# One token-layout projection, rows by transposition, block-diagonal queries and DMA-placed maxima in a 16-head attention

## The edit

The three projections and the scale become one matmul of 400 columns for each half of the tokens (`wall`), with tokens in the partitions. ScalarE and VectorE split q and k there into high and low parts (`qrow`, `krow`, 32 columns a head), and PE turns them to rows with 16 transpositions for each sequence. The queries instead of the keys are made block diagonal (`qD`), by eight DMAs of 32 partitions for each sequence in place of GpSimd's 16 copies. The maxima are transposed eight heads at a time, and 16 DMAs of one row of 1 KB each write them into `qD`, in place of the additions on VectorE. All 24 DMAs are issued by SP in a fixed order. The scores now take one matmul of 512 columns for each of 16 units, the maxima two of 256. Copies of v and of the residual move to GpSimd.

```diff
@@ -935,189 +935,174 @@
...
+        wall = sb("wall", [P, WIDTH])
+        wo, wgate, gb = sb("wo", [P, D]), sb("wgate", [P, D]), sb("gb", [P, 1])
+        sw, swq = sb("sw", [P, H, HD]), sb("swq", [P, H, HD])
+        xn, xT, th, qs = sb("xn", [P, R, D]), sb("xT", [P, seq]), sb("th", [P, R, H]), sb("qs", [P, R, H, HD])
+        qrow, krow = sb("qrow", [P, R, H, ROWS]), sb("krow", [P, R, H, ROWS])
+        qT = [sb(f"qT{i}", [P, NG // 2, seq], F32R) for i in range(2)]
+        qD = [sb(f"qD{i}", [P, NG, HG, seq], F32R) for i in range(2)]
+        kT = [sb(f"kT{i}", [P, NG, seq], F32R) for i in range(2)]
+        vnew = sb("vnew", [P, R, D])
         va = [sb(f"va{i}", [P, R, H, ROWS]) for i in range(2)]
+        nmax = sb("nmax", [P, R, H])
+        mrow = [sb(f"mrow{i}", [HH, seq], F32R) for i in range(2)]
+        probs = [sb(f"probs{i}", [P, 2, seq]) for i in range(PB)]
...
+            def bands(t, half):
+                sp.wait_ge(s["qT_ready"], 2 * t + half + 1)
+                after(sp, s["scores_done"], H * (t - 2) + HH * (half + 1) if t >= 2 else 0)
+                f = slice(2 * half, 2 * half + 2)
+                for i in range(HG):
+                    band = slice(ROWS * i, ROWS * (i + 1))
+                    sp.dma_start(qD[t % 2][band, f, i, :].bitcast(F32), qT[half][band, :, :].bitcast(F32)).then_inc(s[f"qD_loaded{half}"], 16)
+            def max_rows(t, half):
+                sp.wait_ge(s["mrow_ready"], 2 * t + half + 1)
+                for j in range(HH):
+                    g, i = 2 * half + j // HG, j % HG
+                    row = ROWS * i + MAXROW
+                    sp.dma_start(qD[t % 2][row:row + 1, g, i, :].bitcast(F32), mrow[half][j:j + 1, :].bitcast(F32)).then_inc(s[f"max_loaded{half}"], 16)
+            sp.wait_ge(s["rows_zeroed"], 3)
+            for t in range(-2, n):
+                if 0 <= t + 1 < n:
+                    bands(t + 1, 1)
+                if t >= 0:
+                    max_rows(t, 1)
+                if t + 2 < n:
+                    bands(t + 2, 0)
+                if 0 <= t + 1 < n:
+                    max_rows(t + 1, 0)
...
-                for g in range(NG if pre else 0):
-                    pool.wait_ge(s["kw_ready"], 2 * (t + 2) + g // 2 + 1)
-                    after(pool, s["exp_done"], t * H + HG * (g + 1) if cur else 0)
+                if nxt:
+                    pool.wait_ge(s["v_ready"], t + 2)
+                    after(pool, s["av_done"], H * t)
                     pool.sem_inc(s["pturn"], 1)
-                    for i in range(HG):
-                        m = pool.tensor_copy(keysD[par][ROWS * i:ROWS * (i + 1), g, i, :],
-                                             kw[par][ROWS * i:ROWS * (i + 1), g, :])
-                    m.then_inc(s["keys_ready"], 1)
...
+                    pool.tensor_copy(va[1 - par][:, :, :, 0:HD],
+                                     vnew[:].rearrange("p r (h d) -> p r h d", h=H)).then_inc(s["va_ready"], 1)
+                if pre:
+                    pool.wait_ge(s["xn_ready"], t + 3)
+                    pool.sem_inc(s["pturn"], 1)
+                    pool.tensor_copy(Y[:, bass.ds((t + 2) * R, R), 0:D], xn[:]).then_inc(s["y_formed"], 1)
...
+            def scores(t, par, u):
+                g, pair, kt, k = u // HG, u // 2 % 2, u % 2, t * H + u
+                if u == 0:
+                    pe.wait_ge(s["max_loaded0"], ROW_DMAS * (t + 1))
+                if u == HH:
+                    pe.wait_ge(s["max_loaded1"], ROW_DMAS * (t + 1))
+                after(pe, s["exp_done"], k - 1)
+                pe.matmul(p2[u % 2][:], kT[par][:, g, kt * P:(kt + 1) * P], qD[par][:, g, 2 * pair:2 * pair + 2, :],
+                          start=True, stop=True).then_inc(s["scores_done"], 1)
+            def form_max(t, par, h):
+                g, i, half = h // HG, h % HG, h // HH
+                if h % HH == 0:
+                    pe.wait_ge(s[f"qD_loaded{half}"], BAND_DMAS * (t + 1))
+                    pe.wait_ge(s["kT_ready"], 2 * t + half + 1)
+                after(pe, s["nmax_done"], t * H + h - 1)
                 for r in range(R):
+                    m = pe.matmul(p1[h % 2][:, r, :], qD[par][:, g, i, r * P:(r + 1) * P], kT[par][:, g, :],
                                   start=True, stop=True)
+                m.then_inc(s["smax_done"], 1)
+            def turn_rows(half):
+                for r in range(R):
+                    for g in range(2):
+                        f = slice((2 * half + g) * HG, (2 * half + g + 1) * HG)
+                        o = slice(g * seq + r * P, g * seq + (r + 1) * P)
+                        pe.transpose(pA[:, 0, o], krow[:, r, f, :], K.ident[:])
+                        m = pe.transpose(pA[:, 1, o], qrow[:, r, f, :], K.ident[:])
+                m.then_inc(s["kq_turned"], 1)
+            def turn_max(t, half):
+                pe.wait_ge(s["nmax_done"], H * t + HH * (half + 1))
+                for r in range(R):
+                    m = pe.transpose(pC[0:HH, r * P:(r + 1) * P], nmax[:, r, HH * half:HH * (half + 1)], K.ident[:])
+                m.then_inc(s["nmax_turned"], 1)
...
+                    if b == 0:
+                        if prev:
+                            weigh(t - 1, 1 - par, NG - 1)
+                        if nxt:
+                            pe.wait_ge(s["kT_ready"], 2 * (t + 1) + 1)
+                            pe.wait_ge(s["qT_ready"], 2 * (t + 1) + 1)
+                            if prev:
+                                after(pe, s["y_written"], t - 1)
+                            turn_rows(1)
+                    if b == 2 and cur:
+                        after(pe, s["on_ready"], 2 * (t - 1) + 1 if prev else 0)
+                        turn_max(t, 1)
...
+                    if b == 5 and pre:
+                        pe.wait_ge(s["xT_ready"], t + 3)
+                        if nxt:
+                            pe.wait_ge(s["qT_ready"], 2 * (t + 1) + 2)
+                        for r in range(R):
+                            m = pe.matmul(pA[:, r, 0:WIDTH], xT[:, r * P:(r + 1) * P], wall[:], start=True, stop=True)
+                        m.then_inc(s["proj_done"], 1)
...
+                    if b == 8 and pre:
+                        pe.wait_ge(s["qlo_ready"], t + 3)
+                        pe.wait_ge(s["klo_ready"], t + 3)
+                        turn_rows(0)
+                    if b == 10 and nxt:
+                        if prev:
+                            pe.wait_ge(s["tg_ready"], t)
...
+                    if b == 1 and nxt:
+                        act.wait_ge(s["kq_turned"], 2 * (t + 1) + 2)
+                        act.copy(kT[1 - par][:, NG // 2:NG, :], pA[:, 0, :]).then_inc(s["kT_ready"], 1)
+                    if b == 2 and cur:
+                        act.wait_ge(s["nmax_turned"], 2 * t + 2)
+                        after(act, s["max_loaded1"], ROW_DMAS * t)
+                        act.copy(mrow[1][:], pC[0:HH, 0:seq]).then_inc(s["mrow_ready"], 1)
...
+                    if b == 5 and pre:
+                        act.wait_ge(s["proj_done"], t + 3)
+                        after(act, s["qs_ready"], t + 2)
+                        act.activation(th[:], pA[:, :, ZC:ZC + H], ACT.Tanh, scale=0.5)
+                        after(act, s["kq_turned"], 2 * (t + 2))
+                        for r in range(R):
+                            act.copy(krow[:, r, :, 0:2 * HD].rearrange("p h (k d) -> p h k d", k=2).bitcast(F32R),
+                                     pA[:, r, KC:KC + D].rearrange("p (h a d) -> p h a d", h=H, a=1).to_broadcast([P, H, 2, HD]))
+                        after(act, s["va_ready"], t + 2)
+                        act.copy(vnew[:], pA[:, :, VC:VC + D]).then_inc(s["v_ready"], 1)
+                    if b == 6 and pre:
+                        act.wait_ge(s["qs_ready"], t + 3)
+                        act.copy(twice(qrow, 2), qs[:].rearrange("p r (h a) d -> p (r h) a d", a=1).to_broadcast([P, R * H, 2, HD])).then_inc(s["qhi_ready"], 1)
...
+            def low(to, x, high):
+                return v.tensor_tensor(to, x, high, ALU.subtract)
+            def maxima(t, h):
+                v.wait_ge(s["smax_done"], t * H + h + 1)
+                if h % HH == 0:
+                    after(v, s["nmax_turned"], 2 * (t - 1) + h // HH + 1)
+                v.tensor_reduce(nmax[:, :, h], p1[h % 2][:], AX.X, ALU.max, negate=True).then_inc(s["nmax_done"], 1)
+            def queries_turned(t, half):
+                v.wait_ge(s["kq_turned"], 2 * t + half + 1)
+                after(v, s[f"qD_loaded{half}"], BAND_DMAS * t)
+                v.tensor_copy(qT[half][:].rearrange("p g q -> p (g q)"), pA[:, 1, :]).then_inc(s["qT_ready"], 1)
...
+                    if b == 5 and pre:
+                        v.wait_ge(s["v_ready"], t + 3)
+                        after(v, s["qhi_ready"], t + 2)
+                        v.scalar_tensor_tensor(qs[:], th[:, :, :, None].to_broadcast([P, R, H, HD]), 1.0,
```

(281 more changed lines are left out.)

149 lines of the change are left out of this document (18 added, 131 removed).

## The program it belongs to

```python
def _L1_ffn_ref(src, q_w, k_w, v_w, out_w, gate_w, gate_b, scale_w, ...):
    b, s, d = src.shape              # 32, 256, 128
    h = scale_w.shape[0]             # 16 heads of hd = 8 features
    q = (src @ q_w).reshape(b, s, h, hd).transpose(0, 2, 1, 3)
    k = (src @ k_w).reshape(b, s, h, hd).transpose(0, 2, 1, 3)
    v = (src @ v_w).reshape(b, s, h, hd).transpose(0, 2, 1, 3)
    scores = jnp.einsum('bhqd,bhkd->bhqk', q, k) / np.float32(np.sqrt(hd))
    scale = jax.nn.sigmoid(jnp.einsum('bhsd,hd->bhs', q, scale_w)) * 2.0
    scores = scores * scale[..., None]
    aw = jax.nn.softmax(scores, axis=-1)
    out = jnp.einsum('bhqk,bhkd->bhqd', aw, v).transpose(0, 2, 1, 3).reshape(b, s, d)
    gate = jax.nn.sigmoid(out @ gate_w + gate_b)
    attn = out * gate @ out_w
    x = _ln(src + attn, n1_g, n1_b)
    ...                              # then the experts

x = x + 0.5 * _L1_ffn_ref(_layernorm(x, axis=-1), ...)   # g1
x = x + _L1_attn_ref(_layernorm(x, axis=-1), ...)
x = x + 0.5 * _L1_ffn_ref(_layernorm(x, axis=-1), ...)   # g2
```

## The kernel as it stood

| | |
|---|---|
| median time | 4224.56 us |
| profiled execution, its own time | 4227.21 us |
| its span in the trace | 4225.5 us |
| mean granted TensorE clock | 0.903 |
| PE busy | 3403.3 us (81%) |
| DVE (VectorE) busy | 3079.4 us (73%) |
| ACT (ScalarE) busy | 1801.1 us (43%) |
| POOL (GpSimd) busy | 783.2 us (19%) |
| attention g1a, its first to last score matmul | 1538.9 to 2314.6 us |

### Profiler output for the unedited kernel

One profiled execution on the slowest core, in us unless ns is written; L12 is line 12 of the kernel. 1 busy time (PEld: TensorE's weight loads), 2 busy tenths in 40 slices (PEclk: granted clock), 3 DMA queues, 4 the chain that ended last, 5 costly groups with the idle time before them and its releaser, 6 DMA issues. The chain is left out here.

```text
span 4225.5 us, 68270 instructions
## 1 busy us (share of the span) xinstructions
PE 3403.3 (81%) x18859; PEld 2407.4 (57%) x18859; DVE 3079.4 (73%) x8379; ACT 1801.1 (43%) x3493; POOL 783.2 (19%) x1386
## 2 busy tenths in 40 slices
PE   5999998989999968888888467166588898895590
PEld 3666665556666646666666445144366666665360
DVE  5777776667777768888886645799688888786367
ACT  2333333533333335555555344211255555554362
POOL 0000000000000023222321534000222222223450
PEclk8999998999999979999999578588799999995695
DMA  4333331033333300000000121000000000001212
GB/s 126 110 113 114 111 110 42 0 97 109 111 113 114 103 4 1 0 0 0 0 0 1 55 61 59 28 0 0 4 1 0 0 0 0 0 1 46 59 54 80
DMA packets 155523, 193.20 MB, mean 46 GB/s; under 512 B 27178, under 2 KB 81138, under 8 KB 155378
## 3 DMA queue, kind: packets, MB, share of 16 engines
q1 hardware_dynamic: 144034, 170.96, 13.3%
q0 software_dynamic: 9216, 19.19, 1.3%
q10 hardware_dynamic: 2128, 1.37, 0.1%
HBM read 165.40 MB, written 26.00 MB: 45 GB/s over the span
## 5 line engine op out<-in xcount | busy, mean ns | idle before, releaser
L452 ACT ACTIVATE silu_f<-pg_f 128x512 f32<-128x512 f32 x512 | 306.4, 598 | 727.2 <-PE pg_f L387 726.6
L478 DVE TENSOR_TENSOR gated_f<-silu_f,pu_f 128x512 f32<-128x512 f32 x512 | 350.4, 684 | 278.5 <-PE pu_f L387 198.1
L436 PE MATMUL po_f<-hid_f,wd 128*128 128x512 f32 x1024 | 523.5, 593 | 1.0 <-DVE hid_f L486 0.8
L1305 DVE TENSOR_REDUCE nmax_g1a<-p_g1a 128x2 f32<-128x512 f32 x512 | 349.4, 683 | 113.1 <-PE p_g1a L1037 108.7
L1305 DVE TENSOR_REDUCE nmax_g2a<-p_g2a 128x2 f32<-128x512 f32 x512 | 349.2, 683 | 112.6 <-PE p_g2a L1037 108.2
L486 DVE TENSOR_TENSOR hid_f<-gated_f,wide_f 128x512 f32<-128x512 f32 x512 | 354.4, 692 | 42.3 <-DVE biased_f L535 7.7
L385 PE MATMUL pg_f<-xTh_f,wgh 128*128 128x512 f32 x512 | 367.8, 718 | 0.0
L1204 ACT ACTIVATE probs_g2a<-p_g2a 128x512 f32<-128x512 f32 x512 | 293.0, 596 | 130.8 <-PE p_g2a L1053 130.2
L1204 ACT ACTIVATE probs_g1a<-p_g1a 128x512 f32<-128x512 f32 x512 | 293.0, 596 | 129.7 <-PE p_g1a L1053 129.1
L1009 POOL CAST keysD_g1a<-kw_g1a 32x256 fp32r<-32x256 f32 x512 | 214.0, 418 | 577.3 <-DVE kw_g1a L1264 554.9
L1009 POOL CAST keysD_g2a<-kw_g2a 32x256 fp32r<-32x256 f32 x512 | 214.0, 418 | 576.5 <-DVE kw_g2a L1264 554.1
(11 more groups left out here) (540 smaller groups left out, 7644.1 us busy)
## 6 DMA issues: line engine op xcount, KB each, us to landing
wide_f<-wrow_f SPq DMA_DIRECT2D x1024, 128.0 KB, 2.9
xb_g1e<-moe_sorted SPq DMA_DIRECT2D x72, 66.0 KB, 1.9
xb_g2e<-moe_sorted SPq DMA_DIRECT2D x72, 66.0 KB, 1.8
yg_g1e<-moe_result SPq DMA_DIRECT2D x8, 512.0 KB, 4.1
yg_g2e<-moe_result SPq DMA_DIRECT2D x8, 512.0 KB, 4.1
out_dram<-X SPq DMA_DIRECT2D x1, 4096.0 KB, 15.9
wrow_f<-wT_f SPq DMA_DIRECT2D x32, 64.0 KB, 1.6
moe_result<-yb_g1e,xb_g1e POOLq DMA_INDIRECT x72, 2.2
```

The costliest lines, as they stand in the source:

```text
L436: pe.matmul(po[:], K.wd[:, p, :], hid[p % HB][:], start=(p == 0), stop=(p == pairs - 1)).then_inc(s["down_done"], 1)
L452: act.activation(silu[p % 2][:], pg[p % 2][:], ACT.Silu).then_inc(s["silu_done"], 1)
L478: v.tensor_tensor(gated[p % 2][:], silu[p % 2][:], pu[p % 2][:], ALU.mult).then_inc(s["gated_done"], 1)
L1305: v.tensor_reduce(nmax[:, g, r, 2 * pair:2 * pair + 2], p1[u % 2][:], AX.X, ALU.max, negate=True).then_inc(s["nmax_done"], 1)
```

## Measured

New time over old: 1.0425, so slower.

The kernel after takes 4406.19 us (median of four runs, 4396.49 to 4409.9) against 4224.88 us before: ratio 1.0425, with a 95% interval of 1.0406 to 1.0443. It is 181 us slower, where 154 us less was forecast.

The account below looks back on a forecast made before the run. PE was taken to set the pace, busy about 21.7 of some 24.2 us a sequence. Net 2.4 us from each of 64 sequences, 154 us in all, gave 4070 us, 8 times in 10 between 3995 and 4160.

Parts of the forecast that it names:

- PE's saving: On PE per sequence: padded projections out, one projection and 16 transpositions in, about 1.9 us saved; waits and smaller terms perhaps 1.5.
- The length of the DMA chain: On SP's queue: eight maxima rows need about 6.8 us, and four band DMAs in front can add 2.5.
- The time allowed for it: The schedule gives the row DMAs six of 16 steps, about 8 us; expected stall up to 1 us a sequence.
- The other side: Row DMAs late for both halves, 2 us each beyond the saving: about 25.5 us a sequence, 4310 us; slower given 0.12.

## Looking back

### Why the prediction was wrong

**The main cause.** The kernel became slower because PE waits before the scores for the rows of maxima, which DMAs write into the queries. SP issues them one at a time, 0.63 us each, eight for half of the heads and behind four other DMAs, and PE reaches the scores before the last has landed. These waits are 202.5 and 204.8 us in the two attentions, 407 us of PE standing still. They outweigh what the rest of the change saved, and the kernel became 181 us longer. With the row DMAs and their waits left out (the scores then use zero for the maxima) the kernel took 3922.81 us, 483 us less. With two rows in each DMA, so that the same bytes need half as many issues, it took 4015.0 us, 5% less than before the change. With the four DMAs ahead of the rows issued by GpSimd instead, it took 4167.74 us.

**PE's saving: right, and too small.** The forecast took 3.4 us of PE from a sequence: 6.3 us of padded projections out, 4.4 us of one projection and 16 transpositions in, and about 1.5 us more for waits and smaller terms. The starts of the first and the last normalization of an attention lie 31 sequences apart: 764.5 us before (1496.1 to 2260.6), 24.7 each; 837.4 after (1494.3 to 2331.7), 27.0 each; and 619.6 without the row DMAs (1491.3 to 2110.9), 20.0 each. So the rest of the change is worth 4.7 us a sequence, and 302 us in all. Some 3.2 us of it are PE work (89.75% of 24.7 us before, 94.54% of 20.0 without the row DMAs); the rest are waits.

**The length of the DMA chain: right.** The forecast priced eight rows with four bands in front at 6.8 and 2.5 us, 9.3 together. In the trace the way from the turned maxima to the release of PE is 8.64 us for the first half of the heads (1911.65 to 1920.29) and 9.91 us for the second (1898.14 to 1908.05).

**The time allowed for it: the step that failed.** The forecast let six of 16 steps cover this chain and took them for about 8 us, which fits six sixteenths of the 21.7 us of PE work that it counted in a sequence before the change. It thus took all steps as alike, and as long as they had been. In the kernel after, PE went through the six steps of the first half in 4.80 us (1911.65 to 1916.45); they hold none of the projection and none of the row transpositions. Those of the second half took 7.56 us (1898.14 to 1905.70). The chain overran them by 3.84 and 2.35 us. The sum was also drawn wrongly from its own numbers: 9.3 against 8 is 1.3 us late in each half, 2.6 a sequence, yet "up to 1 us" was written; measured were 6.2.

**The saving made the cover shorter.** PE's timeline of the kernel before shows what the same steps took there. The six steps of the first half run from the start of the first line to that of the second, those of the second half from the end of the third line to the start of the fourth:

```profile
1829.60 0.61 PE L1119 MATMUL pB_g1a<-wo_g1a,og_g1a 128*128 128x128 f32 x4
...
1835.87 0.40 PE L1053 MATMUL p_g1a<-qb_g1a,keysD_g1a 128*128 128x256 f32 x2
...
1838.54 0.39 PE L1037 MATMUL p_g1a<-keysD_g1a,qa_g1a 128*128 128x512 f32 x1
...
1850.39 0.59 PE L1053 MATMUL p_g1a<-qb_g1a,keysD_g1a 128*128 128x256 f32 x2
```

That is 6.3 us for the first half (1829.60 to 1835.87) and 11.5 for the second (1838.93 to 1850.39), PE's waits in between included. The steps were uneven before the change, and the change itself took about 1.5 and 3.9 us out of them. At the old pace they would have covered the chain of the second half and not that of the first. Whatever PE no longer does in these steps shortens the time that hides the DMAs, and the chain, whose length SP sets, does not shrink with it.

**The clock: not foreseen.** Behind the wait of 3.9 us PE ran 4.1 us at a granted clock of 0.58, and a stretch of 100 us came down from 1.00 to 0.93. Without the row DMAs it was 1.00 again, and 483 us came back where the waits themselves were 407. No run measured the clock's part of the other 76 us by itself. An estimate from the rows: 4.1 us at 0.58 lose 1.7 us in each of 64 sequences, 110 us, while PE's other waits grew by about 0.6 us a sequence, 38 us, when the row DMAs were left out (24.9 us between 1650 and 2150 us, about 25 sequences, against 7.6 in about 18.5), which leaves some 72 us. With the bands issued by GpSimd, a wait of 2.2 us was again followed by 4.1 us at 0.58 (1833.30 to 1837.40). With two rows in a DMA, a wait of 1.27 us was followed by 4.0 us at 1.00 (1831.50 to 1835.50).

**The other side, as named.** Late rows in both halves, 2 us each beyond what was saved, was named as the way to a slower kernel, at 4310 us. The mechanism is the one that came; it was given 12 in 100. Its size was too small, and its sum does not follow from its words: 2 us in each half beyond the saving are 4 us a sequence and would make about 4480 us, while the 25.5 us a sequence behind 4310 are only 1.3 more than the 24.2 it started from. Measured were 6.2 us of waits against 4.7 saved, and the lost clock.

**Two rules on DMAs.** The Trainium skill, "DMA: Bandwidth & Descriptors", section "Rules for kernel authors", tells authors to coalesce many small transfers into a large one; the run with two rows in a DMA agrees, 391 us faster for the same bytes. The same section of the Trainium skill says that spreading DMAs over several issuing engines does not help bandwidth and saves only the issuing sequencer's time. The run with the bands on GpSimd agrees: it gained 238 us, and issue time is what its chain was short of.

### What to carry to other kernels

Where an engine's additions are replaced by many small DMAs, count the issues, not the bytes: add up the issues of one queue between the moment the data is ready and the moment it is needed, those of other transfers in front included. Read the time that covers them from the steps in between, at the pace they will have after the change, not from the mean of all steps. Where the chain is too long, join rows into fewer DMAs before moving them to another queue: that gave 391 us here, the other queue 238. A wait that an engine did not have before can cost it clock as well.

### What the runs showed of the hardware

Issuing a DMA from SP in this loop took 0.63 us for 1 KB (eight in 5.02 us), 0.63 for 2 KB (four in 2.50) and 0.65 for 64 KB (four in 2.61); the size did not matter. All of these move data within SBUF, the memory on the chip; ahead of the loop SP issued the loads of the weights from DRAM 0.47 us apart (1487.58 to 1489.94), and no run shows what makes the difference. GpSimd issued the same 64 KB DMAs in 0.53 us each (four in 2.11). A DMA that reads two partitions and writes them side by side into one took no more issue time, 0.63 us, than one that copies a single row.
